# A four-layer graph network on one core: gathered tiles turned two groups ahead, and rank one-hots built from key rows that a DMA spreads

**Profiler page.** One profiled execution on the slowest core, in us unless ns is written; L12 is line 12 of the kernel. 1 busy time (PEld: TensorE's weight loads), 2 busy tenths in 40 slices (PEclk: granted clock), 3 DMA queues, 4 the chain that ended last, 5 costly groups with the idle time before them and its releaser, 6 DMA issues. The chain is left out here.

```text
span 5607.3 us, 78920 instructions
## 1 busy us (share of the span) xinstructions
PE 3515.0 (63%) x18564; PEld 2836.9 (51%) x18564; DVE 3331.2 (59%) x7488; ACT 1872.8 (33%) x4237; POOL 3325.9 (59%) x3471
## 2 busy tenths in 40 slices
PE   6665667776777776667656666165656555565552
PEld 5655555565556555545444444155544555455551
DVE  6986545554455555899947777644444444444444
ACT  3555445454355444222223333122221222122221
POOL 4777555554455554577647666347762777447771
PEclk8776877777777778899956777577677777787776
DMA  3888566665466662588728998258871888448881
GB/s 112 246 236 227 161 164 174 173 172 152 129 174 173 175 172 80 164 234 235 217 74 235 249 246 232 70 159 236 236 220 58 230 236 237 133 139 237 236 232 54
DMA packets 951879, 1026.09 MB, mean 183 GB/s; under 512 B 299638, under 2 KB 830384, under 8 KB 951768
## 3 DMA queue, kind: packets, MB, share of 16 engines
q1 hardware_dynamic: 788584, 581.90, 35.3%
q0 software_dynamic: 163184, 442.91, 30.3%
HBM read 573.05 MB, written 449.15 MB: 182 GB/s over the span
## 5 line engine op out<-in xcount | busy, mean ns | idle before, releaser
L1209 POOL DMA_INDIRECT WORK<-table,idxbuf x2744 | 2617.0, 954 | 1625.6 <-issue 763.7
L1254 DVE TENSOR_TENSOR_SCAN WORK<-maskbuf,WORK,e_fm 128x512 f32<-128x512 bf16 x1372 | 1681.1, 1267 | 949.0 <-PE e_fm L1224 938.9
L1224 PE MATMUL e_fm<-ident,WORK 128*128 128x128 f32 x5488 | 1023.9, 347 | 1035.5 <-DMA WORK<-table,idxbuf 794.8
L1278 ACT ACTIVATE WORK<-e_em 128x512 f32<-128x512 f32 x1372 | 770.9, 590 | 2143.4 <-PE e_em L1233 2113.0
L1224 PEld LDWEIGHTS e_fm<-ident,WORK 128*128 128x128 f32 x5488 | 818.3, 180 | 1197.6 <-DMA WORK<-table,idxbuf 803.6
L1233 PE MATMUL e_em<-ident,WORK 128*128 128x128 f32 x5488 | 1068.1, 360 | 365.5 <-DVE WORK L1254 362.4
L1233 PEld LDWEIGHTS e_em<-ident,WORK 128*128 128x128 f32 x5488 | 945.5, 194 | 402.0 <-issue 357.3
L1271 ACT ACTIVATE WORK<-WORK,wbuf 128x256 f32<-128x256 f32 x1176 | 498.2, 494 | 301.4 <-DMA WORK<-table,idxbuf 301.4
L1606 POOL DMA_INDIRECT WORK<-table_attention,idxbuf x392 | 380.9, 972 | 182.0 <-issue 110.6
L830 DVE SCALAR_TENSOR_TENSOR ARENA<-e_rb,upto 128x128 bf16<-128x128 f32 x392 | 90.6, 288 | 624.2 <-PE e_ra L859 624.2
L1636 PE MATMUL att_o<-WORK 128*128 128x264 f32 x784 | 292.8, 537 | 0.0
(11 more groups left out here) (306 smaller groups left out, 4641.6 us busy)
## 6 DMA issues: line engine op xcount, KB each, us to landing
edge_results<-WORK SPq DMA_DIRECT2D x686, 512.0 KB
edge_results_attention<-WORK SPq DMA_DIRECT2D x98, 544.0 KB
WORK<-table,idxbuf POOLq DMA_INDIRECT x2744
maskbuf<-nst_dst SPq DMA_DIRECT2D x294, 128.0 KB, 4.1
maskbuf<-low_src SPq DMA_DIRECT2D x294, 128.0 KB, 4.8
ARENA<-dst_row SPq DMA_DIRECT2D x98, 256.0 KB
table<-ARENA SPq DMA_DIRECT2D x35, 640.0 KB, 3.2
maskbuf<-low_dst SPq DMA_DIRECT2D x98, 128.0 KB
```

Source lines behind the costliest of these rows:

```text
L1209: eng.indirect_dma_start(G[:, q * GT + k, 0:D], None, T, bass.IndirectOffsetOnAxis(ap=idxbuf[:, q, k:k + 1], axis=0)).then_inc(got[q].sem, 16)
L1224: last = eng.transpose(fm[:, q % 2, h, k * P:(k + 1) * P], G[:, q * GT + k, h * P:(h + 1) * P], ident[:, :])
L1254: last = eng.tensor_tensor_scan(S[:, q % 2, h, :], maskbuf[:, q, :], fm[:, q % 2, h, :], S[:, 1 - q % 2, h, GT * P - 1:GT * P], op0, op1)
L1278: eng.activation(O[:, q % 2, 2 * pair:2 * pair + 2, 0:D], em[:, pair], ACT.Copy).then_inc(pairs, 1)
```

**Starting point.**

| what | value |
|---|---|
| time, median of 3 runs | 5610.91 us (5610.37 to 5611.13) |
| time of the profiled execution | 5609.05 us, of which the span of the trace is 5607.3 us |
| busy: PE, DVE, ACT, POOL | 63%, 59%, 33%, 59% of the span |
| granted TensorE clock, mean | 0.756 of full speed |
| gather, line 1209, POOL | 2744 times, 954 ns each, 0.30 us to the next where nothing is awaited |
| scan, line 1254, DVE | 1372 times, 1267 ns each, two for a group |
| forth, line 1224, and hither, line 1233, PE | eight transposes for a group each; 1.97 us or 1.07 us busy for the eight |
| flips of the one-hots, lines 848 and 849, PE | eight for two groups; a pair of them starts every 0.49 us |
| scale, line 1271, ACT | 1.7 us for a group |
| evac, line 1278, ACT | 1.05 us for a group |

**Reference program.**

```python
def _L0_gnn_ref(features, src, dst, edge_w, fc_w, fc_b, ch_w, ch_b, mlp_w, mlp_b):
...
    for l in range(L):
        h = x @ fc_w[l].T + fc_b[l]
        f = h.reshape(n, C, D) * norm_out
        f = jnp.einsum('ncd,cde->nce', f, ch_w[l])
        m = f[src] * edge_w[:, None, None]
        agg = jax.ops.segment_sum(m, dst, num_segments=n)
...
def _L1_gnn_ref(x, src, dst, theta_w, theta_b, phi_w, phi_b):
...
    out = jax.ops.segment_max(e, dst, num_segments=x.shape[0])
...
def _L3_gnn_ref(x, src, dst, thetas, phis, gammas, betas):
...
        e = jax.nn.relu((xj - xi) @ thetas[l].T + xi @ phis[l].T)
        agg = jax.ops.segment_max(e, src, num_segments=N)
...
x = _layernorm(x + _L0_gnn_ref(...))
x = _layernorm(x + _L1_gnn_ref(...))
x = _layernorm(x + _L2_gnn_ref(...))
x = _layernorm(x + _L3_gnn_ref(...))
```

**Modification.**

- `forth` has lead 2 in place of 1, and `scale` lead 3 in place of 2, in all edge passes that have them. `forth` of group s + 2 still stands before `hither` of group s on PE, and `scale` of s + 3 before `evac` of s on ACT.
- In `rank_beside` the transposes of the one-hots on PE (`flip`) and their copies out of PSUM on ACT (`take`) are gone. The two digits of each `src` are stored as rows in DRAM during setup; for every two groups SP loads both rows spread over 98 and 32 partitions, DVE compares them with a per-partition number, and ACT makes the one f32 copy (`widen`). The edge-major low one-hot stays.
- SP's loop goes through `pipelined` in every pass.
- In `e0` the node numbers by `src` are computed at groups 33 to 37 in place of 1 to 5, and the scans of `HIST` read their ones from PSUM.

```diff
@@ setup, sync
+                    eng.wait_ge(masks, 4)
+                    for k in range(2):
+                        eng.dma_start(src_keys[k:k + 1, :].rearrange("o (c p e) -> p (o c) e", c=4, e=P), key_rows[:, k]).then_inc(row_stored, 16)
@@ setup, vector
+                    c.inc(eng.tensor_copy(iota_p[:, :], iota_pi))
...
+                    c.link(eng.tensor_scalar(key_rows_i, rows_i[:, 0], LO.bit_length() - 1, None, ALU.arith_shift_right))
+                    c.link(eng.tensor_copy(key_rows[:, 0], key_rows_i))
+                    c.link(eng.tensor_scalar(key_rows_i, rows_i[:, 0], LO - 1, None, ALU.bitwise_and))
+                    c.link(eng.tensor_copy(key_rows[:, 1], key_rows_i))
+                    eng.sem_inc(masks, 1)
@@ numbers_and_weights_beside, vector
-                    if g == 1:
+                    if g == 33:
                         starts(count_src, start_src)
-                    if g == 3:
+                    if g == 35:
                         spread_both(1, count_src, start_src)
-                    if g == 5:
+                    if g == 37:
                         numbers(1, 1)
...
+                        c.link(eng.tensor_copy(hd[0:HI, 256:257], ones[0:HI, 0:1]))
...
-                        c.inc(eng.tensor_tensor_scan(HIST[0:HI, :, lo], ones[0:HI, 0:1].broadcast_to([HI, ET]),
+                        c.inc(eng.tensor_tensor_scan(HIST[0:HI, :, lo], hd[0:HI, 256:257].broadcast_to([HI, ET]),
@@ rank_beside
+                def on_sync(eng):
+                    def fetch(k, b, turn):
+                        eng.wait_ge(hot, k * 3 + 3)
+                        at_ = ds((k + first) * (RB * P), RB * P)
+                        eng.dma_start(rank_keys[0:HI, b, 0, :], src_keys[0:1, at_].broadcast_to([HI, RB * P])).then_inc(keys_in[b], 16)
+                        eng.dma_start(rank_keys[0:LO, b, 1, :], src_keys[1:2, at_].broadcast_to([LO, RB * P])).then_inc(keys_in[b], 16)
+
+                    return [(at(0, fetch), 6)], []
...
-                    def one_hots(k, b):
+                    def one_hots(k, b, turn):
+                        eng.wait_ge(keys_in[b], turn * 32 + 32)
                         eng.wait_ge(ranked, k + 1)
-                        one_hot(eng, rank_hi[:, b], key_hi, (k + first) * RB, RB, HI).then_inc(hot, 1)
+                        eng.tensor_scalar(rank_t[0:HI, b, 0, :], rank_keys[0:HI, b, 0, :], iota_p[0:HI, :], None, ALU.is_equal).then_inc(hot, 1)
+                        eng.tensor_scalar(rank_t[0:LO, b, 1, :], rank_keys[0:LO, b, 1, :], iota_p[0:LO, :], None, ALU.is_equal).then_inc(hot, 1)
                         one_hot(eng, rank_lo[:, b], key_lo, (k + first) * RB, RB, LO).then_inc(hot, 1)
...
-                    def flip(k, b):
-                        eng.wait_ge(hot, k * 2 + 2)
+                    def meet(k, b, turn):
+                        eng.wait_ge(made_f32, k + 1)
                         eng.wait_ge(ranked, k + 2)
-                        for n in range(RB):
-                            eng.transpose(turned_hot[0:HI, 0, n * P:(n + 1) * P], rank_hi[:, b, n, :], identb[:, :])
-                            last = eng.transpose(turned_hot[0:LO, 1, n * P:(n + 1) * P], rank_lo[:, b, n, :], identb[:, :])
-                        last.then_inc(flipped, 1)
-
-                    def meet(k, b):
-                        eng.wait_ge(taken, k + 1)
...
-                    return [], [(at(0, meet), 0), (at(0, flip), 1)]
+                    return [], [(at(0, meet), 0)]
...
-                    def take(k, b):
-                        eng.wait_ge(flipped, k + 1)
+                    def widen(k, b, turn):
+                        eng.wait_ge(hot, k * 3 + 10)
                         eng.wait_ge(met, k + 1)
-                        eng.activation(rank_t[0:HI, b, 0, :], turned_hot[0:HI, 0, :], ACT.Copy)
-                        eng.activation(rank_t[0:LO, b, 1, :], turned_hot[0:LO, 1, :], ACT.Copy)
-                        eng.activation(rank_tf[0:HI, b, :], turned_hot[0:HI, 0, :], ACT.Copy).then_inc(taken, 1)
-
-                    return [(at(0, take), 0)], []
+                        eng.activation(rank_tf[0:HI, b, :], rank_t[0:HI, b, 0, :], ACT.Copy).then_inc(made_f32, 1)
+
+                    return [], [(at(0, widen), 2)]
@@ edge_pass
-                    if flat:
-                        early, late = beside_on("sync", eng)
-                        pipelined(NG, SETS, eng, *early, (lambda g, q, turn: store(g, q), 0), *late, flat=True)
-                    else:
...
+                    early, late = beside_on("sync", eng)
+                    pipelined(NG, SETS, eng, *early, (lambda g, q, turn: store(g, q), 0), *late, flat=flat)
...
-                    pipelined(NG, SETS, eng, *early, (forth, 1), (hither, 0), *late, flat=flat)
+                    pipelined(NG, SETS, eng, *early, (forth, 2), (hither, 0), *late, flat=flat)
...
-                    scaling = [(scale, 2)] if weighted else []
+                    scaling = [(scale, 3)] if weighted else []
                     pipelined(NG, SETS, eng, *early, *scaling, (evac, 0), *late, flat=flat)
```

More of the change, by code:

```diff
@@ L198, in build @@
             ARENA[:, NT * RW:NT * 3 * RW], ((ET, LO), F32), *[((ET,), BF16)] * 2, ((ET,), F32), ((6, NT), F32), ((HI, 2), BF16))
-        rank_hi, rank_lo, rank_t, rank_tf, rank_tmp, sel, rank = carve(
-            AGW_BASE, ((3, RB, HI), BF16), ((3, RB, LO), BF16), ((3, 2, RB * P), BF16), ((3, RB * P), F32),
+        rank_keys, rank_lo, rank_t, rank_tf, rank_tmp, sel, rank = carve(
+            AGW_BASE, ((3, 2, RB * P), BF16), ((3, RB, LO), BF16), ((3, 2, RB * P), BF16), ((3, RB * P), F32),
             ((RB, P), BF16), ((RB, LO), F32), ((2, RB), F32))
@@ L209, in build @@
         ident = sb("ident", [P, P])
+        iota_p = sb("iota_p", [P, 1])
         identb = sb("identb", [P, P], BF16)
@@ L246, in build @@
         flag_src = dram("flag_src", [EP, 1])
+        src_keys = dram("src_keys", [2, EP], BF16)
         count_src, start_src = sb("count_src", [HI, LO]), sb("start_src", [HI, LO])
@@ L275, in setup @@
             part = E % P
-            rows_w, zero_w, masks_w, misc = carve(
-                TURNED, ((5 * 4, P), F32), ((4 * ET,), F32), ((2, 4, P), BF16), ((2 * RW + P,), F32))
+            rows_w, zero_w, masks_w, keys_w, misc = carve(
+                TURNED, ((5 * 4, P), F32), ((4 * ET,), F32), ((2, 4, P), BF16), ((2, 4, P), BF16), ((2 * RW + P,), F32))
             rows_i = rows_w[0:CH, 0:8, :].bitcast(I32).rearrange("p (s c) e -> p s c e", s=2)
             rows_f = rows_w[0:CH, 8:20, :].rearrange("p (s c) e -> p s c e", s=3)
-            mask_rows = masks_w[0:CH]
+            mask_rows, key_rows = masks_w[0:CH], keys_w[0:CH]
+            key_rows_i = rows_w[0:CH, 8:12, :].bitcast(I32)
             zero = zero_w
@@ L285, in setup @@
             prev_f = misc[0:CH, RW + D + P // 2 + 4:RW + D + P // 2 + 8]
-            key_tmp, iota_i, fc, ch, fcb, fcb_wide, hot, added, XT, TMP, spread = carve(
+            key_tmp, iota_i, fc, ch, fcb, fcb_wide, hot, added, XT, TMP, spread, iota_pi = carve(
                 WORK, ((2, ET), I32), ((ET,), I32), ((LAYERS * 2, D), F32), ((LAYERS * 2, D), F32), ((LAYERS * 2,), F32),
                 ((LAYERS * 2, P), F32), ((2 * HB * (HI + LO),), BF16), ((HB, LO), F32), ((NODE_UNROLL, D), F32),
-                ((NODE_UNROLL, D), F32), ((P,), F32))
+                ((NODE_UNROLL, D), F32), ((P,), F32), ((1,), I32))
             oh_hi = hot[:, 0:2 * HB * HI].rearrange("p (s a w b) -> p s a w b", s=2, b=2, w=HI)
@@ L313, in _ @@
                     eng.iota(iota_i[:, :], pattern=[[1, ET]], base=0, channel_multiplier=0).then_inc(zeroed, 1)
+                    eng.iota(iota_pi, pattern=[[0, 1]], base=0, channel_multiplier=1).then_inc(zeroed, 1)
                     eng.memset(rows_f[:, 2], 0.0).then_inc(padded, 1)
@@ L318, in _ @@
                     eng.memset(X[:, NT - 1, :], 0.0).then_inc(padded, 1)
-                    eng.wait_ge(zeroed, 3)
+                    eng.wait_ge(zeroed, 4)
                     eng.affine_select(out=ident[:, :], in_=ident[:, :], compare_op=ALU.not_equal, fill=1.0,
@@ L327, in _ @@
                     eng.memset(spread[0:HI, 0:4 * NT], 0.0).then_inc(zeroed, 1)
-                    eng.wait_ge(zeroed, 4)
+                    eng.wait_ge(zeroed, 5)
                     eng.affine_select(out=spread[0:HI, 0:4 * NT], in_=spread[0:HI, 0:4 * NT], compare_op=ALU.not_equal, fill=1.0,
@@ L334, in _ @@
                     eng.memset(low_sent, LOW).then_inc(zeroed, 1)
-                    eng.wait_ge(zeroed, 8)
+                    eng.wait_ge(zeroed, 9)
                     eng.memset(sent[0:1, D + HEADS:RW], LOW).then_inc(zeroed, 1)
@@ L384, in _ @@
                                a["L3_gnn_betas"].rearrange("(o l) d -> o (l d)", o=1), LAYERS * D)
-                    eng.wait_ge(zeroed, 9)
+                    eng.wait_ge(zeroed, 10)
```

(44 more changed lines are left out.)

**Forecast.** It took POOL's gathers to bound the unweighted and nearly the first pass, a PE and DVE ring the rank passes, and scale's lead to slow the first: 5611 - 60 + 82 + 5, about 5638 us, between 5530 and 5730.

**Outcome.** Change in run time: +0.37%.

The kernel after takes 5629.33 us (median of 9 runs, 5624.21 to 5639.52), the kernel before in runs beside it 5610.37 us: a ratio of 1.0037, 95% interval 1.0027 to 1.0048. It is slower by about 20 us. The forecast was 5638 us.

What follows compares the result with a forecast made beforehand.

Steps and rivals of the forecast that it cites:

- the likeliest case: Whole kernel: slower than before by over 0.2%, given a chance of 0.58.
- the loop: First pass: evac, its buffer's next gather, landing, scale and evac; 19.7 us, over four groups 4.9 us, over three 6.6 us.
- the landing: First pass: issue and landing of a group's gathers take 10.1 us before; less traffic should shorten it.
- +82 us: First pass: loss from scale at lead 3, 0.84 us in each of 98 groups.
- the step from 6.6 to 6.0 us: First pass: 6.6 us a group over three groups, taken as 6.0 us because less traffic should shorten the landing.
- a ring of PE and DVE: Rank passes: bound them before at 6.67 us a group; DVE stands 6.36 us for rank matmuls per two groups.
- The net term of -60 us: Rank passes: flips leave, forth enters; about 0.65 us less for two groups, 98 such pairs in two passes.
- its case for a faster kernel: First pass near 5.3 us a group (+14 us), rank passes 6.1 us (-110 us), about 5515 us; faster: chance 0.33.
- forth's share: Rank passes: forth, 1.1 to 2.0 us, enters between scan and hither; 1.35 us for two groups.
- 5 us for longer starts and the setup: Outside the steady passes: longer starts and four DVE operations in setup add 5 us.
- POOL's pace of 5.0 us a group: Unweighted passes: four gathers of 1.25 us on POOL a group; nothing taken off POOL, so counted as unchanged.
- a loop of four groups: Unweighted passes: the loop through forth goes from five groups to four and stays near 5 us.

**Why the prediction was right, and where it was not.**

The measured time, 5629 us, is inside the range of 5530 to 5730 us, slower by 0.37% as the likeliest case had it, and 9 us from the 5638 us forecast. The terms behind it were not all as good as the sum.

**The main cause.** The kernel is slower because scale moved to three groups ahead stands in ACT's order before the copy of finished results. ACT can then not copy group g out before group g + 3 has been gathered. The copy is what lets the indices and weights of g + 6 be loaded, and the gather of g + 6 waits for those. So a buffer's round trip, 18.3 us in the mean, serves three groups and no longer four. With that one number changed in the kernel before, and nothing else, the time went from 5605.9 to 5700.6 us, and the first weighted pass from 509 to 592 us. In the kernel after, the round trip is in the mean 7.9 us from copy to gather, 7.7 us until the rows are there and 2.7 us of scaling and copying.

**What the parts are worth.** With both leads put back and the rest of the change kept, the kernel took 5401.65 us, 3.7% less than before. Scale's lead then adds 145 us (5546.91 us) and forth's lead another 82 us (5629.33 us); the kernel before took 5603.8 to 5610.4 us beside these runs, so each step is good to several us. The part of the change that works is the rewrite that took the transposes of the one-hots off PE and their copies off ACT; the two longer leads lose more than it gains.

**The loss in the first pass: right in mechanism and size, wrong in one reading.** The forecast took 19.7 us for the loop from the trace of before, 6.6 us a group over three, guessed that less traffic would shorten the landing so that 6.0 us is left, and gave +82 us. Measured: 6.09 us a group and +88 us. The landing did not get shorter, though the DMA share fell from 0.84 to 0.70: it is 7.7 us from a group's first gather to its scale both before and after. The forecast had 10.1 us for it and 6.8 us from copy to gather, because it took the gather at 413.09 us for the first of its group; it is the third, and the group whose scale runs at 413.19 was gathered from 405.58 on. In that turn the parts are 9.3 us from copy to gather, 7.2 us to the next scale and 2.7 us, 19.2 us. What fell away is time in which the loads were already there and POOL was busy with earlier groups: 10.3 us from copy to gather in the mean before, 7.9 us after. So the step from 6.6 to 6.0 us had the wrong reason, and that it came out within 0.1 us is luck.

The Trainium skill, "Perfetto Trace Analysis", section "Optimization Strategy", says that a gap that repeats on the engine that should be saturated can mean too little room for the next tile, and names buffer count and tile size. The trace has such a gap, POOL's 3.69 us for the weights' load, but the six buffers were the same before and after; what changed was how many of them the order on ACT leaves free to turn.

**The gain in the rank passes: right in kind, too small in size.** The forecast was that the eight flips, 2.0 us for two groups, leave a ring of PE and DVE, that forth enters it, and that 0.65 us for two groups is left, -60 us in both passes. With the flips out and the leads as before, the passes went from 652 and 653 us to 561 and 559: 1.9 us for two groups, the price of the flips almost exactly. With forth and scale at their longer leads they took 607 and 608 us, -90 us in both. The net term of -60 us was too careful by 30 us; 6.2 us a group is nearer to the 6.1 us that the forecast had put in its case for a faster kernel. Of what the rewrite gave, scale's lead took about 23 us a pass back (583 us with scale's lead alone) and forth's lead about 24 us more. The forecast had put forth's share at 1.35 us for two groups, two thirds of the gain; it was 0.5 us (24 us over 49 pairs).

That forth enters the ring of PE and DVE is not the whole account of its cost. With scale three ahead ACT stands for a gather in 93 of 98 groups of a rank pass, against 5 before, so the buffer's round trip limits these passes as well, as the forecast had said that it would. It took 18.0 us for three groups, and 18.8 us once forth was two ahead: 0.25 us a group, which is the 24 us of a pass. In the code forth of s + 2 stands before `hither` of s and both wait for the scan of s, which puts forth into this loop too. What forth's lead would cost in the ring alone no run shows, since with both steps two ahead the kernel took 5947.8 us for another reason (the two engines then take turns).

**The unweighted passes: wrong in size.** The forecast said that they stay, with 5 us for longer starts and the setup. They took 22 us more together (+2, +6, +8, +6). With forth back at lead 1 they are at 494, 489, 489 and 489 us again, so it is forth's lead that costs them. Of the 5 us, setup and start took 1.6 us, by the start of the first gather. The step that failed was to take POOL's pace of 5.0 us a group as out of reach of a loop of four groups that was itself put near 5 us. Windows of 50 us over the gathers of the sixth pass, before (41 gathers in each full window) and after:

```profile
4484.00:4534.00 50.00, 37.79 (x41) 0.74 0.86 234
4534.00:4584.00 50.00, 37.81 (x41) 0.74 0.83 239
```

```profile
4543.00:4593.00 50.00, 37.59 (x40) 0.83 0.84 232
4593.00:4643.00 50.00, 35.93 (x38) 0.68 0.84 232
```

Two of POOL's stops in the sixth pass after:

```profile
4607.60 0.94 POOL L1217 DMA_INDIRECT WORK<-table,idxbuf  x1 [1.86 <-issue]
...
4641.95 0.94 POOL L1217 DMA_INDIRECT WORK<-table,idxbuf  x1 [0.89 <-DMA maskbuf<-low_src]
```

The loss is spread over the whole pass and is no matter of the start: 38 to 41 gathers in 50 us where there were 41. Before, and with forth back at lead 1, POOL never stood over 0.32 us between two gathers of such a pass. In the kernel after it did so 50 times in the last three passes, 20 us beyond the usual 0.30 us in all, which is their whole loss. Some 12 us of that, in 43 stops, lie before the first gather of a group, which waits for the loads that follow the copy of six groups earlier, as with the second line. The other 8 us are seven stops of 1.2 to 1.9 us before the second gather of a group, as in the first line; the profile names no cause for them, and it stays open. That the loads came late by the loop through forth and the copy is argued from the order of the code; no run changed that loop's length by itself.

**What fell out.** The gain was put 30 us too small, the losses 17 us (unweighted passes) and 6 us (first pass) too small. They cancel, and that is luck: the sum is closer than its terms. The granted clock plays no part in the comparison: its mean is 0.756 before, 0.751 after and 0.757 with both leads put back (in the run with both steps two ahead it is lower, 0.712).

**What to carry to other kernels.**

A step that runs ahead on an engine which also frees buffers shortens nothing by itself: each iteration more of lead ties the release of a buffer to a later arrival, and n buffers with lead m leave n - m groups for one round trip. Before raising a lead, read the round trip in the trace (release, loads, transfer, use) and divide it by the groups that are left; here 18.3 us over three is 6.1 us, above the 5.0 us that the gathers need. Two cautions come from this case. Match each transfer to its buffer by counting, not by the nearest time: the forecast was off by half a group. And leave out of the round trip the time in which the buffer lay ready: before, 20.7 us would have given 6.9 us a group over three, but 2.4 us of it, by the difference of the two means, were POOL's work on earlier groups. And test the parts of such a change one by one: a part worth -3.7% was hidden under leads that cost more than that.

**What I had not expected of the hardware.**

The first pass, with both leads put back, is 10 us shorter than before (499 and 509 us). Its second half carries 32 scans over the histogram, whose constant operand was read from SBUF before and is read from PSUM after. From the lists by line, window 465 to 565 us, the gathers of the kernel before and of the kernel with both leads put back:

```profile
L1209 POOL DMA_INDIRECT WORK<-table,idxbuf x77 | 77.4, 1005 | 23.5 <-issue 21.3 <-DMA wbuf<-WE 2.1
```

```profile
L1217 POOL DMA_INDIRECT WORK<-table,idxbuf x81 | 76.6, 945 | 24.7 <-issue 22.2 <-DMA wbuf<-WE 2.4
```

The gathers on POOL take 1005 ns in the mean in one case and 945 ns in the other, and 81 are done where 77 were. The timelines show where the time goes, first before:

```profile
429.00 1.01 DVE L745 TENSOR_TENSOR_SCAN ARENA<-ones,start_src,ARENA 98x392 f32<-98x392 f32 x1
429.35 1.46 POOL L1209 DMA_INDIRECT WORK<-table,idxbuf  x1 [0.30 <-issue]
...
433.43 1.01 DVE L745 TENSOR_TENSOR_SCAN ARENA<-ones,start_src,ARENA 98x392 f32<-98x392 f32 x1
433.61 1.63 POOL L1209 DMA_INDIRECT WORK<-table,idxbuf  x1 [0.30 <-issue]
```

and with the operand in PSUM:

```profile
447.46 1.01 DVE L759 TENSOR_TENSOR_SCAN ARENA<-e_hd,start_src,ARENA 98x392 f32<-98x392 f32 x1
447.87 0.95 POOL L1217 DMA_INDIRECT WORK<-table,idxbuf  x1 [0.30 <-issue]
```

In the kernel before, 26 gathers start while one of these scans runs. They take 1.29 us in the mean and up to 1.71 us, and 24 of them end 0.79 us or more after the scan's end, 21 of them within 0.83 us. The 22 gathers in which a scan starts take 0.95 us, as do those that meet no scan. With the operand in PSUM all 25 gathers that start during a scan take 0.94 or 0.95 us, and the scans take 1.01 us in both kernels. The excess over 945 ns adds up to 9 us, nearly all of the 10 us by which the pass got shorter. No run changed that operand alone, but gathers beside and away from the scans in one and the same trace differ in nothing else that the profile shows. The Trainium skill, "SBUF — State Buffer", section "SBUF: two separate sides", says that a DVE operation with two SBUF inputs and a GpSimd operation that reads SBUF lock each other out for the whole instruction. The trace agrees for a gather that starts during the scan, with these numbers; in the other order the scan, too, takes 1.01 us in the profile, so no wait of the scan is seen.

The other surprise was how hard equal leads hit: with scale and forth both two ahead, the rank passes went to 779 and 787 us from 607, though no instruction was added; the granted clock fell as well, to 0.61 in a window where it had been 0.74, and its part in this is not known.
